# Source numbers of the edges as 16-bit integers in a graph network's first aggregation

### Which function is being tuned?

```python
def _L0_gnn_ref(x, W1, b1, W2, b2, edge_index):
    dst = edge_index[0]
    nbr = edge_index[1]
    agg = jax.ops.segment_sum(x[nbr], dst, num_segments=n)
    cnt = jax.ops.segment_sum(jnp.ones((nbr.shape[0],), x.dtype), dst, num_segments=n)
    mean = agg / jnp.maximum(cnt, 1.0)[:, None]
    return x @ W1.T + b1 + mean @ W2.T + b2

edge_index = jnp.stack([src, dst])
xn = _layernorm(x, axis=-1)
x = x + _L0_gnn_ref(xn, ...) + _L0_mix_ref(xn[None], ...)[0]
```

### Which lines change?

The source numbers are converted once more, to int16, beside the float32 copy; the int16 copy is stored in DRAM and loaded back to all partitions, half as many bytes. L592 and L595 compare the int16 values with the same float32 scalar per partition as before. A scratch tile of `steps_phase` is replaced by part of another one.

```diff
-        self.KB = sb("src_rows", [P, 2, BATCH, P])
+        self.KB = sb("src_rows", [P, 2, BATCH, P], I16)
...
-        junk = sb("junk", [P, ET])
...
+        sh = sb("src_short", [P, SCOLS, P], I16)
...
-                sp.dma_start(flat(g.srows, 0, [P, P], [P * P, SCOLS], [1, P]), sf[:, :, :]).then_inc(s_st, 16)
+                sp.dma_start(flat(g.srows, 0, [P, P], [P * P, SCOLS], [1, P]), sh[:, :, :]).then_inc(s_st, 16)
...
-                    dve.tensor_scalar(out=junk[:, :], in0=sall[:, :], scalar1=kf[:, c:c + 1], scalar2=0.0,
+                    dve.tensor_scalar(out=cut(pn, 0, [1, ET]), in0=sall[:, :], scalar1=kf[:, c:c + 1], scalar2=0.0,
...
-                dve.tensor_copy(sf[:, :, :], gs[:, :, :]).then_inc(s_gf, 1)
+                dve.tensor_copy(sf[:, :, :], gs[:, :, :])
+                dve.tensor_copy(sh[:, :, :], gs[:, :, :]).then_inc(s_gf, 1)
...
-    g.srows = nc.dram_tensor("srows", [SROWS, P], F32)
+    g.srows = nc.dram_tensor("srows", [SROWS, P], I16)
```

More of the change, by code:

```diff
@@ L9 @@
 I32 = mybir.dt.int32
+I16 = mybir.dt.int16
 U32 = mybir.dt.uint32
```

### What did one profiled run look like?

The page is one execution under the profiler, slowest core; times in us unless marked ns, Lnnn a source line. Parts: engine busy times, 40 slices in busy tenths (PEclk is TensorE's granted clock), DMA queues, the critical chain, the costliest instruction groups (busy, mean ns, idle before and its releaser), DMA issues. The chain is left out here.

```text
span 5749.8 us, 94930 instructions
## 1 busy us (share of the span) xinstructions
PE 3853.1 (67%) x15238; PEld 2333.2 (41%) x15241; DVE 3492.6 (61%) x11989; ACT 1687.0 (29%) x5296; POOL 2704.6 (47%) x2292
## 2 busy tenths in 40 slices
PE   0886676666799999660865887576666674219990
PEld 0332333322477777550643444343333333116660
DVE  3665555556799999761445333677777777204443
ACT  0223333323232323110002231366666662001110
POOL 1116888865488888313021000677777771330006
PEclk9987777767799999865558999668888876559995
DMA  5336777755477777705223111344444440341114
GB/s 138 124 133 113 115 113 116 111 87 81 80 106 105 104 103 105 201 19 190 86 88 120 43 37 51 108 118 118 118 118 118 119 116 8 139 143 63 62 59 138
DMA packets 448370, 591.33 MB, mean 103 GB/s; under 512 B 68436, under 2 KB 376491, under 8 KB 447268
## 3 DMA queue, kind: packets, MB, share of 16 engines
q0 software_dynamic: 184000, 280.60, 28.2%
q1 hardware_dynamic: 236952, 285.24, 16.1%
q10 hardware_dynamic: 27360, 24.92, 1.2%
HBM read 328.75 MB, written 262.60 MB: 103 GB/s over the span
## 5 line engine op out<-in xcount | busy, mean ns | idle before, releaser
L648 POOL DMA_INDIRECT agg<-rows,idx x880 | 1440.8, 1637 | 481.3 <-ACT rows L626 215.5
L2516 POOL DMA_INDIRECT ring<-projected,ix x880 | 862.5, 980 | 848.2 <-ACT ix L2702 580.2
L2801 PE MATMUL pa<-weighted,one_hot 128*128 128x264 f32 x1760 | 719.7, 529 | 291.4 <-DVE weighted L2642 276.2
L661 PE MATMUL pr<-XN,mt 128*128 x1760 | 735.4, 515 | 24.6 <-ACT mt L632 0.8
L2801 PEld LDWEIGHTS pa<-weighted,one_hot 128*128 128x128 f32 x1760 | 357.2, 240 | 556.9 <-issue 261.0
L1884 POOL DMA_INDIRECT y_in<-expert_out,expert_row x150 | 143.8, 959 | 853.5 <-PEq L1877 805.0
L626 ACT ACTIVATE rows<-pr 128x260 f32<-128x260 f32 x880 | 340.6, 387 | 584.9 <-POOLq L647 330.8
L632 ACT ACTIVATE mt<-pm 128x128 f32<-128x128 f32 x880 | 241.2, 274 | 603.0 <-PE pm L670 590.9
L2642 DVE TENSOR_TENSOR weighted<-ring,step_weight 128x264 f32<-128x264 f32 x880 | 365.2, 420 | 86.4 <-issue 78.3
L2651 DVE TENSOR_TENSOR XN<-pa,XN 128x264 f32 x880 | 376.6, 428 | 54.9 <-DVE XN L2651 29.7
L1050 PE MATMUL py<-z,WS 128*128 128x256 f32 x1700 | 401.9, 381 | 2.9 <-DVE z L955 2.9
(11 more groups left out here) (359 smaller groups left out, 6439.0 us busy)
## 6 DMA issues: line engine op xcount, KB each, us to landing
src_rows<-srows SPq DMA_DIRECT2D x110, 512.0 KB, 5.1
agg_in<-agg SPq DMA_DIRECT2D x40, 650.0 KB, 7.0
xi<-expert_in SPq DMA_DIRECT2D x190, 128.0 KB, 2.0
expert_out<-yo ACTq DMA_DIRECT2D x190, 128.0 KB, 1.7
expert_in<-zeros SPq DMA_DIRECT2D x47, 512.0 KB, 5.2
agg<-zeros SPq DMA_DIRECT2D x75, 260.0 KB, 2.3
agg<-rows,idx POOLq DMA_INDIRECT x880
ring<-projected,ix POOLq DMA_INDIRECT x880, 2.8
```

The lines of the kernel that those rows point to most:

```text
L648: pool.indirect_dma_start(out=self.g.agg[a][:, :], out_offset=bass.IndirectOffsetOnAxis(ap=self.IDX[:, h, j:j + 1], axis=0), in_=self.R[:, ...
L661: pe.matmul(self.pr[:, j % 2, 0:GW], self.MT[:, j % 4, :], cut(self.g.XN, at * GW, [1, GW]), start=True, stop=True).then_inc(self.s_r, 1)
L2516: pool.indirect_dma_start(out=RG[:, b, j, :], out_offset=None, in_=flat(g.xp, 0, [XW, NP], [1, XW]), in_offset=bass.IndirectOffsetOnAxis(a ...
L2801: pe.matmul(pa[:, j % 4, 0:AW], OH[:, j % 4, :], PR[:, j % 4, :], start=True, stop=True).then_inc(s_pa, 1)
```

### What were the times without the change?

| what | value |
|---|---|
| median of 3 runs | 5752.38 us (5749.74 to 5753.68) |
| the profiled execution's own time | 5751.55 us |
| its span in the profile | 5749.8 us |
| mean granted TensorE clock, of full speed | 0.786 |
| TensorE, VectorE, ScalarE, GpSimd busy | 67%, 61%, 29%, 47% of the span |
| query product L955, VectorE, 128x1024 float32 | 1219 ns mean |
| load of `src_rows`, 110 times | 512 KB each, 5.1 us to landing |

### What happened to the run time?

| what | before | after |
|---|---|---|
| median | 5753.03 us (5749.74 to 5758.99, 4 runs) | 5804.59 us (5800.54 to 5808.48, 4 runs) |
| the profiled execution's own time, its span | 5751.55 us, 5749.8 us | 5806.05 us, 5804.3 us |
| mean granted TensorE clock, of full speed | 0.786 | 0.770 |

The account below looks back on a forecast made before the run. The prediction took GpSimd's scatters to bound the key stage and VectorE the query stage. Saving 16 us in the query stage, less at most about 1.2 us for the extra copy, gave about -15 us: 5737 us, range 5722 to 5752.

Parts of the forecast that it names:

- A faster compare is worth nothing in the key stage: Key stage, 400 of 880 steps: GpSimd's 344 scatters of 1581 ns set the pace, so a faster compare gains nothing.
- The int16 compare takes the one-hot compare's slot: Query stage, L592: with only 16-bit tensors it takes L590's 0.16 us in place of 0.20 us, 0.04 us saved.
- the masked count keeps its own: Masked count L595: one of its two sources is still float32, so it was expected to keep its 0.27 us.
- 400 x 0.04 = 16 us come off the turns: Query stage, 400 steps: VectorE is never idle before L592, so time saved there shortens the turns, 16 us in all.
- The prediction's lesser rival: Query stage: GpSimd or TensorE takes over at once and half the gain goes, 5745 us; no chance of its own given.
- The halved loads and stores give nothing: Loads and stores of the source numbers: halving them gains nothing, as no wait that matters is for src_rows.
- the extra copy costs up to about 1.2 us: Extra copy before the first stage: it was priced at a cost of at most about 1.2 us.
- The strongest way to end slower: Query stage: int16 L592 loses its faster form and takes 0.27 us, 28 us more, 5780 us; any slower result 0.08.

### Why was the prediction wrong?

**The main cause of the measured outcome** is a cost that the prediction put at almost nothing. It priced the second conversion to int16 by its own time alone, at most about 1.2 us. The conversion is one more VectorE instruction, and it moved VectorE's loop in the second layer's graph part, 372 instructions in three unrolled turns, by one place. There the loop no longer stayed loaded: each branch back came with five transfers of 8 KB on the instruction queue (85 more over the kernel), VectorE stood idle for about 5.8 us there in place of 1.75 us, and the stage took 1191.6 us in place of 1133.1 us. With one instruction fewer and all of the change kept, the kernel took 5743.5 us against 5754.1 us before; with one instruction more in the kernel before, and nothing of the change, 5812.6 us; with 127 more in the change, 5742.1 us. So about 61 us of loss (5804.6 - 5743.5) lie on a gain of about 10.6 us. That 5743.5 us lies near the forecast of 5737 us is luck: about 7 us of the gain go with a halved store that the prediction put at nothing, and of the 16 us that it forecast for the query stage about 2 us came.

The Trainium skill, "Runtime: NRT & Kernel Launch", section "Instruction fetch mechanics", says that an engine's instruction memory holds only two blocks and that a taken branch to a target outside them forces a fetch before execution goes on. The traces agree with the forced fetch, and its price here is about 4 us a round (5.8 - 1.75). The transfers that they show are of 8 KB, where that section speaks of blocks of 16 KB; how many stay loaded, no run here shows.

Point by point:

- *A faster compare is worth nothing in the key stage, where GpSimd's scatters set the pace.* Held: from the first compare to the last key product both traces have 1048.0 us, though the compare got faster.
- *The int16 compare takes the one-hot compare's slot, 0.16 in place of 0.20 us, and the masked count keeps its own.* Held: 0.16 us, and 0.27 us as before. The Trainium skill, "VectorE: DVE Perf Modes", section "What auto-detection actually checks", says that the fastest of the engine's modes asks, beside other conditions, that every tensor be 16-bit. The slots agree: 0.16 us with all tensors 16-bit, 0.20 us with float32 in.
- *In the query stage VectorE is 98.4% busy and never idle before the compare, so 400 x 0.04 = 16 us come off the turns.* This step failed. From first shuffle to last evicted rows the stage went from 822.5 to 820.7 us, hardly more than traces with the same compare differ (822.5 and 824.6 us with float32, 820.7 to 822.6 us with int16). VectorE's share fell to 96.9%, and a wait that the trace before doesn't have appeared: 11.1 us for TensorE, ahead of the division. With the compare left out of the stage altogether that wait grew to 49.9 us and the stage still took 818.3 us. A busy share near 100% didn't mean that VectorE held the others up. The prediction's lesser rival, that TensorE or GpSimd takes over at once, is nearer to what came, with about 2 of 16 us left and not half. The trace before had the sign. This is TensorE's only wait for VectorE in 1560:2320 us, from the waits of the kernel before:

```profile
PEld py L1050 <- DVE z L955: 1.8, 6, 0.3
```

  TensorE lost 1.8 us of 760 to VectorE, so a faster VectorE could give little.
- *The halved loads and stores give nothing, and the extra copy costs up to about 1.2 us.* Both terms failed, the second by what it left out. The copy's own time was small, 0.55 us from its start (71.80 us) to the next instruction's, but its place in the program cost the 61 us told above. And the step layout got shorter by 7.5 us, copy included. Its end waits for the steps' window numbers, stored right behind the source numbers and loaded back. The timeline of that wait, before:

```profile
99.20 0.35 DVE L1201 COPY step_windows<-windows_k 1x224 int32<-1x224 int32 x1 [16.37 <-DMA windows_k<-wsteps]
```

  and after:

```profile
92.02 0.35 DVE L1203 COPY step_windows<-windows_k 1x224 int32<-1x224 int32 x1 [9.44 <-DMA windows_k<-wsteps]
```

  The two kernels profiled with a float32 store (before, and before with one instruction more) have this wait at 16.4 and 16.0 us; the four with an int16 store (the change, and it with one instruction fewer, with 127 more and without the query stage's compare) have it at 9.4, 10.0, 9.5 and 9.4 us. It goes with the halved store; that the store is the cause is not shown by itself, as no run changed it back alone.
- *The strongest way to end slower is that the int16 compare loses its faster form, 5780 us.* Not what happened: the compare took 0.16 us. The loss came from a part of the kernel that the prediction didn't look at, since its source is unchanged.

Not settled: the rest of the 10.6 us gain beyond the layout's 7 us. The 2 us of the query stage are within the spread of single traces, which differ by some microseconds elsewhere too: from the layout to the first compare 344.4 us before, 338.7 us after, 346.6 us with one instruction fewer, with no difference in the program there that would explain it. The largest such step, 8.5 us, is most of why the lead shrinks before the second layer. From the query stage's last evicted rows to the first rows sent to the experts the trace has 267.9 us before and 276.4 us after. In the merge of the accumulators there, the 200 products with the neighbours' weights took 411 ns each before and 454 ns after, at a granted clock of 0.91 to 1.00 against 0.84 over most of it. With one instruction fewer they took 452 ns, with 127 more 415 ns. So this goes neither with the int16 values nor with the fetches; its cause stays open.

### What carries over to other kernels?

Adding or removing a single instruction moves every later loop in that engine's program. Where a loop of several hundred instructions then slows down with idle time under "issue" at its branch back, look at the instruction queue's packets before any theory on data, and try the loop an instruction back or some further on. To price a saving on a busy engine, read how long the other engines waited for it in that stage, not its busy share: here 98.4% busy went with 1.8 us of waits, and about 2 us came off.

### What did the runs show of the hardware that was not expected?

- A shift of a 372-instruction loop by one instruction cost 58 us (the change) and 60 us (the kernel before with one instruction more) in 18 rounds, and a shift by 128 cost nothing (1131.7 us for the stage, 1133.1 us before).
- While the loop fetched, TensorE's mean granted clock in 4000:4100 us was 0.72 of full speed, in place of 0.84, and with one instruction fewer 0.83. TensorE's longest wait for VectorE in the stage was 8.1 us, in place of 3.6 us. This stretch, after:

```profile
4000.00:4100.00 100.00, 68.21 (x184) 39.62 (x184) 73.01 (x242) 57.36 (x172) 73.61 (x75) 0.72 0.42 114
```

  TensorE's busy share there is no lower than before (66.2%), though it did fewer matmuls (184 for 196): at the lower clock each took longer (the step matmul 552 ns in the mean, for 529). How much of the 58 us went this way was not separated.
- With a store halved from 448 to 224 KB just ahead of a short one, the wait for the short one's read-back was 6 to 7 us shorter, in four traces against two.
